# Softmax denominators summed by TensorE straight from the exponentials

### What is the reference?

```python
q, k, v = Wq @ x + bq, Wk @ kv + bk, Wv @ kv + bv      # per batch; 16 heads of 16 channels
attn = softmax(q * scale . k)                          # 512 queries x 512 keys for each head
mean = attn @ v
ex2  = attn @ (v * v)
std  = sqrt(relu(ex2 - mean * mean))
x    = (instance_norm(x) * std + mean) * mask          # then the second attention, on this x
```

### Which lines change?

The pair adds of GpSimd, the adds of VectorE, their two buffers (8 KB per partition each) and their semaphores are gone. Instead TensorE multiplies each key block of the exponentials by the same ones, and adds all four key blocks of all heads up in `den`. In each sub the order by step is now attention, denominators, attention, denominators, where before it was attention in the first two steps, nothing in the last two, and denominators once in eight steps.

```diff
-            def denominators(d, g):
-
-                pe.wait_ge(*sum_done.after(d, GROUP * g + GROUP))
-                if g == 0:
+            def denominators(d, sub, kb):
+
+                g = sub // 2
+                if sub == 0 and kb == 0:
                     pe.wait_ge(*den_copied.after(d, 0))
                 for i in range(GROUP):
-
-                    last = nc.tensor.matmul(den[32 * i:32 * i + 32, :], pick[:, g, :], pairs[1][:, i, :],
-                                            start=(g == 0), stop=(g == HEADS // GROUP - 1))
-                last.then_inc(den_done.sem, 1)
+                    last = nc.tensor.matmul(den[32 * i:32 * i + 32, :], pick[:, g, :], probs[sub % 2][:, i, kb % 2, :],
+                                            start=(g == 0 and kb == 0), stop=(g == HEADS // GROUP - 1 and kb == KB - 1))
+                if kb % 2 == 1:
+                    last.then_inc(den_done.sem, 1)
...
-                    if quad < 2:
-                        if sub < 0 and exists(b - 1):
-                            attend(b - 1, 1 - p, SUBS - 1, 2 + quad)
-                        if sub >= 0 and exists(b):
-                            attend(b, p, sub, 2 * (sub % 2) + quad)
-                    if t % 8 == 3:
-                        if group < 0 and exists(b - 1):
-                            denominators(b - 1, HEADS // GROUP - 1)
-                        if group >= 0 and exists(b):
-                            denominators(b, group)
+                    if sub < 0 and exists(b - 1):
+                        if quad % 2 == 0:
+                            attend(b - 1, 1 - p, SUBS - 1, 2 + quad // 2)
+                        else:
+                            denominators(b - 1, SUBS - 1, 2 + quad // 2)
+                    if sub >= 0 and exists(b):
+                        if quad % 2 == 0:
+                            attend(b, p, sub, 2 * (sub % 2) + quad // 2)
+                        else:
+                            denominators(b, sub, 2 * (sub % 2) + quad // 2)
...
             def exp(b, t):
...
-                    act.wait_ge(*pair_done.after(b, GROUP * (sub - 1)))
+                    act.wait_ge(*den_done.after(b, sub - 1))
...
-                        act.wait_ge(*den_done.after(d, SUBS // 2))
+                        act.wait_ge(*den_done.after(d, SUBS))
...
-            def pair(b, t):
-
-                sub, i = divmod(t, GROUP)
...
-                nc.gpsimd.tensor_tensor(out=pairs[sub % 2][:, i, :], in0=probs[sub % 2][:, i, 0, :],
-                                        in1=probs[sub % 2][:, i, 1, :], op=ALU.add).then_inc(pair_done.sem, 1)
...
-            def sum_pairs(d, n):
-
-                g, i = divmod(n, GROUP)
-                dve.wait_ge(*pair_done.after(d, 8 * g + 4 + i + 1))
-                nc.vector.tensor_tensor(out=pairs[1][:, i, :], in0=pairs[0][:, i, :], in1=pairs[1][:, i, :],
-                                        op=ALU.add).then_inc(sum_done.sem, 1)
```

More of the change, by code:

```diff
@@ L69 @@
 }
-SUM_LAG = 2
 FILLERS = {_t: [(_kind, -(AT[_kind, _n] // STEPS), _n)
@@ L204, in build @@
         probs = [sb(f"probs{p}", [P, GROUP, 2, T], fp32) for p in range(2)]
-        pairs = [sb(f"pairs{p}", [P, GROUP, T], fp32) for p in range(2)]
         raw = [sb(f"raw{p}", [P, T], fp32) for p in range(2)]
@@ L248, in build @@
             st=STEPS, mx=STEPS, q=2, k=2, v=1, shift=2, k2=1, v2=2, q2=1, s2=2, t2=2, o2=2).items()}
-        att_done, den_done = Tally("att_done", SUBS), Tally("den_done", SUBS // 2)
+        att_done, den_done = Tally("att_done", SUBS), Tally("den_done", SUBS)
         exp_done, max_done = Tally("exp_done", STEPS), Tally("max_done", STEPS)
@@ L263, in build @@
         neg1, neg2, neg3 = Tally("neg1", 2), Tally("neg2", 2), Tally("neg3", 2)
-        v_squared, pair_done, sum_done = Tally("v_squared", 2), Tally("pair_done", STEPS), Tally("sum_done", HEADS)
+        v_squared = Tally("v_squared", 2)
         att_copied, den_copied, inv_made = Tally("att_copied", 4), Tally("den_copied", 1), Tally("inv_made", 1)
@@ L573, in body @@
                     sub, quad = t // GROUP - 1, t % GROUP
-                    group = t // 8 - 1
                     if exists(b):
@@ L797, in part_3 @@
                                         op=ALU.subtract).then_inc(part3[n].sem, 1)
-            def pair(b, t):
-                sub, i = divmod(t, GROUP)
[L802 to L806, removed]
-                nc.gpsimd.tensor_tensor(out=pairs[sub % 2][:, i, :], in0=probs[sub % 2][:, i, 0, :],
-                                        in1=probs[sub % 2][:, i, 1, :], op=ALU.add).then_inc(pair_done.sem, 1)
             def body(b, p):
                 for t in range(STEPS):
-                    if exists(b):
-                        pair(b, t)
                     for n, kind in enumerate("qk"):
@@ L983, in body @@
                                                  negate=True).then_inc(max2_done.sem, 1)
[L984 to L987, removed]
                     d = due(b, t, AT["invert"])
```

### What does the profiler show before the change?

The page is one execution under the profiler, slowest core; times in us unless marked ns, Lnnn a source line. Parts: engine busy times, 40 slices in busy tenths (PEclk is TensorE's granted clock), DMA queues, the critical chain, the costliest instruction groups (busy, mean ns, idle before and its releaser), DMA issues.

```text
span 1648.4 us, 20961 instructions
## 1 busy us (share of the span) xinstructions
PE 1392.1 (84%) x6112; PEld 491.7 (30%) x6112; DVE 1285.6 (78%) x1480; ACT 870.7 (53%) x1185; POOL 940.5 (57%) x728
## 2 busy tenths in 40 slices
PE   3789979899888898888899898988888898998784
PEld 1222322323223232332333233332323233232232
DVE  4677797888888788887888788897887878787743
ACT  2035656564564556455465555655555564555652
POOL 3037665755665566564666466566556666565741
PEclk8689999999898999999899899999999999898996
DMA  6665526353543435454353545435354451441120
GB/s 159 119 108 120 104 85 112 99 113 82 115 111 93 94 91 127 83 110 94 105 103 90 115 97 109 102 102 99 77 128 84 108 107 57 92 92 39 46 67 13
DMA packets 141655, 158.59 MB, mean 96 GB/s; under 512 B 26720, under 2 KB 104304, under 8 KB 141424
## 3 DMA queue, kind: packets, MB, share of 16 engines
q1 hardware_dynamic: 113088, 105.72, 33.7%
q10 hardware_dynamic: 28480, 51.65, 9.5%
HBM read 104.87 MB, written 35.65 MB: 85 GB/s over the span
## 4 chain that ended last, share of the span: by engine, by line
PE 37%; DVE 19%; issue 14%; DMA 9%; POOL 8%; ACT 6%; SPq 6%; ACTq 1%; DVEq 0%; POOLq 0%
PE att L549 7%; PE ring L452 7%; PE ring L535 6%; PE ring L519 6%; DVE row_max L976 6%; POOL pairs L807 4%; DVE pairs L930 4%; ACT probs L606 3%; PE ring L504 3%; SPq L355 3%; PE den L561 2%; DMA shift<-neg_max 2%; PE ring L459 2%; SPq L324 2%; PE ring L498 2%
## 5 line engine op out<-in xcount | busy, mean ns | idle before, releaser
L807 POOL TENSOR_TENSOR pairs<-probs 128x512 f32<-128x512 f32 x512 | 669.4, 1322 | 544.6 <-ACT probs L606 291.4
L976 DVE TENSOR_REDUCE row_max<-ring 128x2 f32<-128x1024 f32 x512 | 619.4, 1215 | 124.6 <-PE ring L535 120.8
L606 ACT ACTIVATE probs<-ring 128x1024 f32<-128x1024 f32 x512 | 518.3, 1023 | 355.0 <-PE ring L519 351.2
L535 PE MATMUL ring<-k_stack,q_stack 97*128 97x512 bf16 x1024 | 324.9, 402 | 65.8 <-ACT probs L606 32.3
L519 PE MATMUL ring<-q_stack,k_stack 100*128 100x512 bf16 x1024 | 320.7, 396 | 60.2 <-issue 13.9
L549 PE MATMUL att<-probs,values 128*32 128x512 f32 x2048 | 289.7, 639 | 8.6 <-ACT probs L606 8.6
L930 DVE TENSOR_TENSOR pairs<-pairs 128x512 f32<-128x512 f32 x256 | 230.2, 901 | 7.8 <-POOL pairs L807 7.3
L519 PEld LDWEIGHTS ring<-q_stack,k_stack 100*128 100x128 bf16 x1024 | 75.2, 99 | 386.9 <-issue 216.1
L535 PEld LDWEIGHTS ring<-k_stack,q_stack 97*128 97x128 bf16 x1024 | 91.7, 101 | 240.2 <-ACT probs L606 66.4
L504 PE MATMUL ring<-probs2T,values 128*128 128x512 f32 x256 | 116.4, 598 | 2.3 <-issue 2.3
L796 POOL TENSOR_TENSOR split<-rest,split 128x512 bf16<-128x512 f32 x64 | 80.3, 1254 | 57.8 <-ACT split L698 57.8
(11 more groups left out here) (78 smaller groups left out, 1333.5 us busy)
## 6 DMA issues: line engine op xcount, KB each, us to landing
q_stack<-parts_q SPq DMA_DIRECT2D x192, 128.0 KB, 4.2
k_stack<-parts_k SPq DMA_DIRECT2D x192, 128.0 KB, 6.9
xs<-x_dram ACTq DMA_DIRECT2D x32, 512.0 KB, 3.7
ctx_v<-ctx_dram ACTq DMA_DIRECT2D x32, 512.0 KB, 3.4
parts_q<-split SPq DMA_DIRECT2D x32, 384.0 KB, 2.8
parts_k<-split SPq DMA_DIRECT2D x32, 384.0 KB, 3.0
ctx_k<-ctx_dram ACTq DMA_DIRECT2D x16, 512.0 KB, 3.9
mean<-raw SPq DMA_DIRECT2D x256, 32.0 KB, 1.9
```

What stands on the lines that cost most here:

```text
L535: last = nc.tensor.matmul(ps[:, j, :], q_stack[o][0:ROW_MAX, head, qb * P:qb * P + P], k_stack[o][0:ROW_MAX, head, :], start=True, stop=True)
L606: nc.scalar.activation(probs[sub % 2][:, i, :, :], slot("st", b, t), ACT.Exp, scale=SCALE)\
L807: nc.gpsimd.tensor_tensor(out=pairs[sub % 2][:, i, :], in0=probs[sub % 2][:, i, 0, :], in1=probs[sub % 2][:, i, 1, :], op=ALU.add).then_in ...
L976: nc.vector.reduce_max(row_max[:, t // 16, 2 * (t % 16):2 * (t % 16) + 2], slot("mx", b + 1, t), axis=AX.X).then_inc(max_done.sem, 1)
```

### How long did it take before?

| what | time |
|---|---|
| median of 3 runs | 1648.11 us (1647.47 to 1648.23) |
| the profiled execution's span | 1648.4 us |
| TensorE matmuls (PE) busy | 1392.1 us, 84% |
| VectorE (DVE) busy | 1285.6 us, 78% |
| GpSimd (POOL) busy | 940.5 us, 57% |
| ScalarE (ACT) busy | 870.7 us, 53% |
| GpSimd adds of key blocks, line 807, 512 of them | 669.4 us, 1322 ns each |
| VectorE adds of pairs, line 930, 256 of them | 230.2 us, 901 ns each |
| matmuls of the denominators, line 561, 512 recorded | 69.9 us |
| matmuls of the attention, line 549, 2048 recorded | 289.7 us |
| mean granted TensorE clock | 0.917 of full speed |

### What was expected?

The prediction took TensorE to bound the kernel where the change acts, with VectorE close behind. Its terms summed as 1648 + 190 - 115 - 20 + 10 = 1713; it predicted 1712 us, range 1665 to 1765.

### Faster or slower?

Run time went up by 1.0%.

The changed kernel takes 1666.23 us (median of 9 runs, 1660.86 to 1673.71) where the kernel before, run beside it, takes 1650.55 us: a ratio of 1.0102, with an interval of 1.0077 to 1.0126. It is slower by 1%, about 16 us, where I had forecast 64 us.

What follows compares the result with a forecast made beforehand.

Steps and rivals of the forecast that it cites:

- More work on the engine that sets the pace: On TensorE, 12 more groups of denominator matmuls per batch at 0.99 us each add 11.9 us, 190 us over 16 batches.
- Idle time taken back, 115 us: About two thirds of TensorE's 11.6 us idle time per batch comes back: 7.5 us per batch or 115 us.
- the filling of bare steps: Steps with only scores and maxima get about 1 us of attention or denominator work, covering TensorE's waits; part of 115 us.
- frees the ring sooner: VectorE, without its adds and its waits for GpSimd, releases the ring that TensorE uses earlier; part of 115 us.
- The new wait for the copy of the denominators, 10 us: At step 5 a batch's first denominators wait about 1 us while ScalarE copies the last batch's from the same bank; 10 us.
- The clock, 20 us: With fewer pauses TensorE's granted clock of 0.93 to 0.95 rises a little, saving 20 us.
- the strongest rival: Loop idle time nearly all filled, TensorE mostly at full clock, 4 us less work per batch: about 1620 us; faster: 0.09.
- The adds do not stand on the path by their own length: The removed adds, 669 us on GpSimd and 230 us on VectorE, do not count by their length; the added matmuls do.

### Why was the prediction wrong in size?

**The main cause of the outcome.** The kernel got only 16 us slower because the two halves of the change nearly cancel. The 192 additional groups of denominator matmuls cost 119 us (1547.6 us with the adds left out and the matmuls not yet added, 1666.2 us with them), and the adds that went were worth 102 us (from 1649.9 to 1547.6 us). The harm of the adds was GpSimd's: put back into the changed kernel as unread work, GpSimd's 512 adds alone bring it to 1753.3 us, VectorE's 256 alone to 1669.6 us. The forecast of 64 us was off above all because it gave the clock 20 us, where the matmuls that the change does not touch got 93 us shorter.

**More work on the engine that sets the pace: right.** I took 0.99 us for a group and 190 us in all. In the loop the denominators grew from 4.1 to 16.6 us per batch, 12.5 us or 200 us in all. As work this was right; as time it came to 119 us. Between the kernel with neither the adds nor the additional matmuls and the changed one a batch gains 12.4 us of denominators, loses 2.5 us of idle time and 2.2 us of the other matmuls' time, as the clock rises from 0.97 to 1.00.

**Idle time taken back, 115 us: right in size, not by the reason put first.** TensorE's idle time fell from 11.6 to 5.2 us per batch, 102 us in all, and that is net of the new wait. I put the filling of bare steps first, those without attention or denominators. That was not it: with attention and denominators of a key block in one step, and two steps of four bare again, the kernel was no slower (1643.4 against 1648.0 us, both with an earlier copy of the denominators). And 3.8 of the 6.4 us came already with the adds left out and no matmul added; that VectorE, rid of the adds, frees the ring sooner was the second reason I gave. That the two came to the size I put down to both is partly luck.

**The new wait for the copy of the denominators, 10 us: right in kind, too small.** It is 18.0 us in 15 pieces, and copying one step earlier took the kernel to 1648.0 us, 18 us less.

**The clock, 20 us: the step that failed.** "With fewer pauses the granted clock of 0.93 to 0.95 should rise a little; I estimate 20 us." It rose to 0.99 to 1.00, and the matmuls that the change does not touch went from 78.5 to 72.7 us per batch, 5.8 us or 93 us in 16 batches: this term was mis-sized by 73 us, more than the 48 us by which the forecast was off. By the terms as measured in the loop the sum is 1648 + 200 - 102 - 93 = 1653 us, where the profiled run has 1659; 5 us of the rest lie ahead of the first copy of the denominators. What I could have read: a clock of 0.94 between two levels of 1 and 0.5 is about 12% of the time at the lower level, in which half of that time, some 6% of the loop, is lost; and I had full clock in the text only as part of the strongest rival, worth 4 us per batch there. Of that rival the clock came true, and the idle time nearly all filled did not (5.2 us per batch are left). Both halves of the change raised the clock: to 0.96 to 0.98 with the adds gone and no more matmuls, to 0.97 to 0.98 with the matmuls and the adds kept, to 0.99 to 1.00 with both.

**"The adds do not stand on the path by their own length": true, and it hid their price.** For a good half of that price GpSimd's adds stood on the path by what they did to four short instructions of VectorE. These four instructions on two columns each took 1.03 to 1.21 us beside them instead of 0.16 to 0.23 us; TensorE paused 2.4 us behind them in 13 of 16 batches, and in nine of these the clock fell as well (to 0.72 over the 6 us around one of them), and the projection behind the pause took up to 5.41 instead of 3.72 us. In all this was 31.6 us of pauses and 14.8 us of slower matmuls. With these four instructions spread over four steps, and GpSimd's adds unchanged, 53 of the adds' 87 us came back (1700.6 us; 47 of 82 by the ratios). Neither GpSimd's waits without adds (1665.8 us) nor as many adds on other data and at other times, behind which this pause was at most 1.6 us and the clock held (1677.8 us), do that harm. The Trainium skill (SBUF — State Buffer, "Who interferes with whom") says that GpSimd and a VectorE instruction with two SBUF inputs or in a two-port mode lock each other out for a whole instruction, and that reductions on this chip stay out of it; this case agrees, with small instructions that grow to about the 1.27 us of an add, and row maxima, reductions that read from PSUM, that take 1215 ns before and 1219 ns after.

**What stays open.** Where the rest of the price of GpSimd's adds, some 35 us, sits in the changed kernel was not tried. In the kernel before, spreading the four instructions gave about 17 us (1629.7 us; 1 to 33 us), not the half of 102 us that I expected. There the two short instructions that write the split row maxima took 1161 and 743 ns, 280 and 215 ns after the change, and the clamp of the second moment 1675 and 683 ns; that the rest sits at these places is argued from the rows and was not tried. With GpSimd's adds alone put back into the changed kernel the clamp is back at 1568 ns, but the two that write the row maxima stay at 334 and 306 ns, so their lengthening takes more than GpSimd's adds.

### What carries over to other kernels?

An engine that is off the path by its own length can still be on it: look for short instructions of its neighbour that take as long as its long ones, and for what waits behind them. On TensorE, count the time at the lower clock as a cost of the pauses: additional work on it then comes partly for free (0.56 to 0.62 us for a group of 0.99 us here). Then split the work: with the pairs of the odd subs added on VectorE, behind the other reads of their steps, the rest summed on TensorE, and the denominators copied out one step earlier, the kernel takes 1619.6 us, 2% less than before and 3% less than after the change; the earlier copy alone is worth 18 us of it.

### What did the runs show of the hardware?

- Nearly equal pauses need not cost the same: behind 3.51 us in the kernel before a group of attention matmuls took 1.94 us, behind 3.17 us in the changed kernel 1.07 us. The first had another pause of 1.02 us just ahead, the second a group of matmuls in its place. But the length alone does not decide, and another pause just ahead is not needed: in another batch of the changed kernel the group behind a pause of 2.72 us, with the same matmuls ahead, took 1.94 us, and with GpSimd's adds put back 13 pauses of 2.42 to 2.44 us at one place ended nine times with the projection at 5.16 to 5.41 us and four times at 3.72 us. What decides was not tried.
- VectorE's add of 128 by 512 takes 901 ns beside GpSimd's adds and 783 ns without them, while its instructions on two columns went from 0.16 to 1.2 us: the short ones lose most.
- As many VectorE adds, 256, cost 7 or 73 us, by the subs that they take and their place in VectorE's queue.
